# Embedding lookups by scan and by gather: table slices split through PSUM beside the scan, and nine tiles of a field copied row by row by two queues

**Profile.** One profiled execution on the slowest core, in us unless ns is written; L12 is line 12 of the kernel. 1 busy time (PEld: TensorE's weight loads), 2 busy tenths in 40 slices (PEclk: granted clock), 3 DMA queues, 4 the chain that ended last, 5 costly groups with the idle time before them and its releaser, 6 DMA issues.

```text
span 522.6 us, 6035 instructions
## 1 busy us (share of the span) xinstructions
PE 490.0 (94%) x2346; PEld 420.5 (80%) x2346; DVE 296.3 (57%) x322; ACT 68.3 (13%) x102; POOL 372.8 (71%) x385
## 2 busy tenths in 40 slices
PE   2999999998999999997999999997999999998986
PEld 2978888886888888886888888886888888887865
DVE  6585555558554455558554545567554455558540
ACT  4200000014000000013000000023000000014003
POOL 7777777777777777778777777777777777777300
PEclk9999999998999999998999999997999999998997
DMA  8973333338422333228533322339533333332200
GB/s 219 264 164 26 28 27 27 27 27 213 83 25 28 27 27 27 29 26 212 82 27 26 27 28 28 26 27 222 72 28 26 28 26 28 27 27 22 18 0 1
DMA packets 20863, 30.09 MB, mean 58 GB/s; under 512 B 8242, under 2 KB 10290, under 8 KB 20835
## 3 DMA queue, kind: packets, MB, share of 16 engines
q0 software_dynamic: 12160, 12.48, 28.6%
q1 hardware_dynamic: 8242, 16.95, 12.7%
q10 hardware_dynamic: 432, 0.29, 0.2%
HBM read 29.67 MB, written 0.01 MB: 57 GB/s over the span
## 4 chain that ended last, share of the span: by engine, by line
PE 84%; DVE 10%; issue 3%; DMA 1%; ACT 1%; SPq 0%; DVEq 0%; ACTq 0%
PE pick_ps L446 68%; PE h_ps L496 9%; DVE picked L308 4%; DVE low L287 4%; PE xt_ps L485 4%; PE h_ps L446 2%; DVE mask L296 1%; DMA table<-L_rec_sparse_tables_dram 1%; PE spread_ps L521 1%; PE spread_ps L436 1%; ACT xt L399 0%; ACT high L391 0%; ACT relu_h L404 0%; SPq L237 0%; SPq L228 0%
## 5 line engine op out<-in xcount | busy, mean ns | idle before, releaser
L251 POOL DMA_INDIRECT x<-L_rec_sparse_tables_dram,field_rows x320 | 308.4, 964 | 97.5 <-issue 97.2
L446 PE MATMUL pick_ps<-high,mask 128*128 128x448 f32 x924 | 349.7, 378 | 20.1 <-DVE picked L308 17.6
L446 PE MATMUL pick_ps<-low,mask 128*128 128x448 f32 x924 | 342.5, 371 | 0.0
L308 DVE TENSOR_TENSOR picked<-pick_ps,one_hot 128x448 f32<-128x448 f32 x132 | 112.4, 926 | 205.0 <-PE pick_ps L446 205.0
L446 PEld LDWEIGHTS pick_ps<-high,mask 128*128 128x128 f32 x924 | 176.9, 191 | 42.5 <-issue 23.0
L446 PEld LDWEIGHTS pick_ps<-low,mask 128*128 128x128 f32 x924 | 177.1, 192 | 13.3
L399 ACT COPY xt<-xt_ps 128x512 f32<-128x512 f32 (+1 forms) x59 | 33.3, 564 | 431.1 <-PE xt_ps L485 431.1
L316 DVE TENSOR_REDUCE x_kept<-picked 128x64 f32<-128x896 f32 x68 | 73.8, 1085 | 2.2
L296 DVE TENSOR_TENSOR mask<-spread_ps,held 128x896 fp32r<-128x896 f32 x68 | 73.3, 1080 | 0.0
L496 PE MATMUL h_ps<-xt,w 128*128 128x512 f32 (+1 forms) x118 | 61.5, 604 | 2.3 <-ACT xt L399 2.1
L485 PEld LDWEIGHTS xt_ps<-eye,x 128*128 128x128 f32 x176 | 21.9, 140 | 22.7 <-issue 22.7
(11 more groups left out here) (32 smaller groups left out, 55.3 us busy)
## 6 DMA issues: line engine op xcount, KB each, us to landing
table<-L_rec_sparse_tables_dram SPq DMA_DIRECT2D x35, 392.0 KB, 5.8
x<-L_rec_sparse_tables_dram,field_rows POOLq DMA_INDIRECT x320, 3.3
table<-L_rec_sparse_tables_dram SPq DMA_DIRECT2D x20, 52.5 KB, 8.4
w<-in_L_rec_W_dram SPq DMA_DIRECT2D x1, 896.0 KB, 12.7
table<-L_rec_sparse_tables_dram SPq DMA_DIRECT2D x15, 56.0 KB, 5.5
x_kept<-L_rec_sparse_tables_dram,field_rows POOLq DMA_INDIRECT x28, 3.4
x<-in_L_rec_user_emb_dram,pair_rows POOLq DMA_INDIRECT x16, 7.1
x<-in_L_rec_item_emb_dram,pair_rows POOLq DMA_INDIRECT x16, 7.1
```

The costliest lines, as they stand in the source:

```text
L251: nc.gpsimd.indirect_dma_start(out=to, out_offset=None, in_=source, in_offset=bass.IndirectOffsetOnAxis(ap=rows, axis=0), element_offset=o ...
L308: nc.vector.tensor_tensor(picked[n % 2][:, :, s].rearrange("p e s -> p s e"), banks_of(n)[k][:, :half].rearrange("p (s e) -> p s e", e=emb ...
L446: mm = nc.tensor.matmul(banks_of(n)[b][:, :half], mask[n % MASKS][:, k, :], part[:, k, b * half:(b + 1) * half], start=(k == 0 and part is ...
```

**Starting point.**

- median of three executions: 521.95 us (521.77 to 525.03)
- the profiled execution: 524.34 us, its span 522.6 us
- TensorE (PE) matmul busy: 490.0 us, 94%
- GpSimd (POOL) gathers, busy: 372.8 us, 71%
- VectorE (DVE) busy: 296.3 us, 57%
- ScalarE (ACT) busy: 68.3 us, 13%
- chain that ended last: PE 84%, DVE 10%, issue 3%
- a gather into the last chunks, issue to landing: 3.4 us (median)

**Computes.**

```python
ue = user_emb[user_ids]                       # 2048 rows of 64 floats, table of 125000 rows
ie = item_emb[item_ids]
se = vmap(lambda t, idx: t[idx])(sparse_tables, sparse_features)   # 26 fields, tables of 12500 rows
concat = concatenate([ue, ie, se.reshape(2048, -1)], axis=-1)      # 2048 x 1792
h = relu(concat @ W1 + b1)                    # hidden 128
return sigmoid(h @ W2 + b2)
```

**Change tried.** The four scanned tiles of field 21 are no longer scanned, so 64 lookups are scanned instead of 68. Of field 21, nine of 16 tiles are copied by plain copies of one row of 256 bytes, with the row's place read into a register first: six tiles (768 rows) by SP's queue, in shares of 16 behind its table loads, and three tiles (384 rows) by ScalarE's queue, eight behind each of 48 scans. The other seven tiles are gathered by GpSimd. The table slices pass through a ring of four, and the high and low parts through a ring of twelve: five slices of the next table are split beside scans of the present one and two at its last scan. For that ScalarE copies each slice, half by half, into the PSUM bank of the transposes, and VectorE subtracts from there. A scan now fills its first bank with seven slices and then its second, where it took both banks slice by slice. VectorE's order of work around a scan follows that. The ring of gathered chunks is three instead of four. The last four tiles get their relu and their product with W2 one by one.

```diff
-RING = 4
+RING = 3
...
-SCANS = [(25, 16), (24, 16), (23, 16), (22, 16), (21, 4)]
+SCANS = [25, 24, 23, 22]
+SINGLE_FIELD = 21
+SP_TILES, ACT_TILES = 6, 3
+SP_ROWS, ACT_ROWS = 16, 8
...
+LOADS = 4
+PARTS = 12
...
+    split_at = {}
+    for a in range(1, tables):
+        for k in range(SLICES):
+            ahead = k < PARTS - SLICES
+            split_at.setdefault((a - 1) * tiles + 5 + 2 * k if ahead else a * tiles - 1, []).append(a * SLICES + k)
+    copy_beside = [n for n in range(MASKS + 1, len(scan) - 8) if (n + 1) % tiles]
+    frees = {a * tiles + tiles - 1 for a in range(tables - 1)}
...
-        return [(f, t) for t in range(first, first + count) for f in fields_of(c) if (f, t) not in scan_at]
+        return [(f, t) for t in range(first, first + count) for f in fields_of(c)
+                if (f, t) not in scan_at and (f, t) not in singles]
...
+        behind = max(scans_for(*part), default=-1) + 1
+        if part[0] == (SINGLE_FIELD + 2) // per_chunk:
+            behind = max(behind, copy_beside[-1] + 1)
...
+    split_before = {j: SLICES + sum(len(i) for m, i in split_at.items() if m <= n) for n in range(len(scan)) for j in after[n]}
...
+        def row_copies(queue, which, at, count):
+            _, starts = nc.values_load_multi_w_load_instructions(
+                single_ids[0:1, at:at + count], [which], min_val=0, max_val=(sparse_vocab - 1) * row_bytes,
+                skip_runtime_bounds_check_because="VectorE has put them between the first and the last row")
+            for n, start in enumerate(starts, at):
+                t, p = n // P, n % P
+                queue.dma_start(place(SINGLE_FIELD, t)[p:p + 1, :].bitcast(U8),
+                                single_table[bass.ds(start, row_bytes)].rearrange("(a n) -> a n", a=1)).then_inc(copied[t], DMA_INC)
...
+            for i in range(tables * SLICES):
+                if i >= LOADS:
+                    sp.wait_ge(low_ready, 2 * (i - LOADS) + 2)
+                elif i == LOADS - 1:
+                    sp.wait_ge(tail_clear, 1)
+                for first, end, rows in load_parts(i % SLICES):
+                    sp.dma_start(table[i % LOADS][first:end, :rows * emb], table_rows(i, first, end, rows)).then_inc(table_loaded[i % LOADS], DMA_INC)
...
+                if i >= SLICES + LOADS - 1:
+                    sp.wait_ge(offsets_ready, 1)
+                    loads = range(SLICES + LOADS - 1, tables * SLICES)
+                    shares = P * SP_TILES // SP_ROWS
+                    early = shares * 3 // 4
+                    end = early * (i - loads[0] + 1) // len(loads) if i < loads[-1] else shares
+                    for n in range(early * (i - loads[0]) // len(loads), end):
+                        row_copies(sp, mybir.EngineType.SP, n * SP_ROWS, SP_ROWS)
...
-            def low_part(a, k):
-                dve.wait_ge(high_ready, a * SLICES + k + 1)
-                nc.vector.tensor_tensor(low[:, k, :], table[:, k, :], high[:, k, :], ALU.subtract).then_inc(low_ready, 1)
+            def low_part(i, h):
+                at = slice(h * half, (h + 1) * half)
+                dve.wait_ge(high_ready, i + 1)
+                dve.wait_ge(half_copied, 2 * i + h + 1)
+                nc.vector.tensor_tensor(low[i % PARTS][:, at], xt_ps[:, :half], high[i % PARTS][:, at], ALU.subtract).then_inc(low_ready, 1)
...
+            for n in range(MASKS, len(scan)):
+                if n > MASKS:
+                    select(n - 1, 1)
+                    add_up(n - 1)
+                    if n + 1 < len(scan):
+                        masks(n + 1)
+                if n in frees:
+                    select(n, 0)
+                    for i in split_at[n]:
+                        low_part(i, 0)
+                        low_part(i, 1)
+                elif n in split_at:
+                    low_part(split_at[n][0], 0)
+                    select(n, 0)
+                    low_part(split_at[n][0], 1)
+                else:
+                    select(n, 0)
+            select(len(scan) - 1, 1)
+            add_up(len(scan) - 1)
...
+            def split(i, jobs_moved):
+                act.wait_ge(table_loaded[i % LOADS], loaded(i))
+                if i >= PARTS:
+                    a, k = (i - PARTS) // SLICES, (i - PARTS) % SLICES
+                    if a == i // SLICES - 1:
+                        act.wait_ge(slice_used, a * (2 * SLICES - PARTS) + k + 1)
                     else:
-                        act.wait_ge(picked_ready, 2 * max(n for n, (b, _) in enumerate(scan) if b == a - 1) + 2)
-                nc.scalar.copy(high[:, k, :], table[:, k, :]).then_inc(high_ready, 1)
+                        act.wait_ge(picked_ready, 2 * (a + 1) * tiles)
+                nc.scalar.copy(high[i % PARTS][:], table[i % LOADS][:]).then_inc(high_ready, 1)
+                if jobs_moved > 0:
+                    act.wait_ge(moved, jobs_moved)
+                for h in range(2):
+                    if i > 0 or h > 0:
+                        act.wait_ge(low_ready, 2 * i + h)
+                    nc.scalar.copy(xt_ps[:, :half], table[i % LOADS][:, h * half:(h + 1) * half]).then_inc(half_copied, 1)
...
-                for j in after[n]:
...
+                for i in split_at.get(n, []):
+                    split(i, sum(len(js) for js in after[:n]))
+                if n in copy_beside:
+                    m = copy_beside.index(n)
+                    for at in range(copies * m // len(copy_beside), copies * (m + 1) // len(copy_beside)):
+                        act.wait_ge(offsets_ready, 1)
+                        row_copies(act, mybir.EngineType.Activation, P * SP_TILES + at * ACT_ROWS, ACT_ROWS)
...
+            def scan_slice(n, k, b):
+                i = scan[n][0] * SLICES + k
+                for part in (high, low):
+                    mm = nc.tensor.matmul(banks_of(n)[b][:, :half], mask[n % MASKS][:, k, :], part[i % PARTS][:, b * half:(b + 1) * half],
+                                          start=(k == 0 and part is high), stop=(k == SLICES - 1 and part is low))
+                return mm
...
             def scan_tile(n):
                 a, t = scan[n]
                 pe.wait_ge(mask_ready, n + 1)
-                for k in range(SLICES):
-                    if t == 0:
-                        pe.wait_ge(low_ready, a * SLICES + k + 1)
-                    scan_slice(n, k)
+                for b in range(2):
+                    pe.wait_ge(picked_read, 2 * read_place(n - 1 if n > FIRST else 0) + b + 1)
+                    for k in range(SLICES):
+                        if t == 0:
+                            pe.wait_ge(low_ready, 2 * (a * SLICES + k) + b + 1)
+                        mm = scan_slice(n, k, b)
+                        if k == SLICES - 1:
...
+                for f, t in singles:
+                    if f in fields_of(c) and first <= t < first + count:
+                        pe.wait_ge(copied[t], P * DMA_INC)
...
```

More of the change, by code:

```diff
@@ L12 @@
 U32 = mybir.dt.uint32
+U8 = mybir.dt.uint8
 P = 128
@@ L63, in rec_mlp @@
     assert 0 < in_last <= per_holder and REACH % 2 == 0 and half <= 512 and SLICES <= REACH
-    assert sorted(f for f, _ in SCANS) == list(range(lowest, fields)) and SCANS[0][1] > MASKS == FIRST + 1
+    assert sorted(SCANS) == list(range(lowest, fields)) and tiles > MASKS == FIRST + 1 == 4
+    assert LOADS == in_last // REACH + 1 and SLICES < PARTS < 2 * SLICES
+    assert SINGLE_FIELD == fields - SCANNED
     sparse_rows = sparse_tables.rearrange("f v e -> (f v) e")
-    scan = [(a, t) for a, (_, count) in enumerate(SCANS) for t in range(count)]
-    scan_at = {(SCANS[a][0], t): n for n, (a, t) in enumerate(scan)}
-    last_of_table = {n for n, (a, t) in enumerate(scan) if t == SCANS[a][1] - 1}
+    scan = [(a, t) for a in range(tables) for t in range(tiles)]
+    scan_at = {(SCANS[a], t): n for n, (a, t) in enumerate(scan)}
+    singles = [(SINGLE_FIELD, t) for t in range(SP_TILES + ACT_TILES)]
+    split_at = {}
[5 more added lines that the diff above has]
+    frees = {a * tiles + tiles - 1 for a in range(tables - 1)}
     def fields_of(c):
@@ L88, in rec_mlp @@
         count += len(gathers_for(*part))
-        ready.append((LEAD_US + GATHER_US * count if gathers_for(*part) else 0.0, max(scans_for(*part), default=-1) + 1, part))
+        behind = max(scans_for(*part), default=-1) + 1
+        if part[0] == (SINGLE_FIELD + 2) // per_chunk:
+            behind = max(behind, copy_beside[-1] + 1)
+        ready.append((LEAD_US + GATHER_US * count if gathers_for(*part) else 0.0, behind, part))
     jobs, after = [], [[] for _ in scan]
@@ L93, in rec_mlp @@
         now += SCAN_US
-        may = [r for r in ready if r[0] <= now and r[1] <= n and n >= FIRST - 1]
+        may = [r for r in ready if r[0] <= now and r[1] <= n and n >= FIRST and n not in frees]
         if may:
@@ L107, in rec_mlp @@
     closes = [max(js) for js in quad_jobs]
-    close_order = sorted(range(quads), key=lambda q: closes[q])
```

(143 more changed lines are left out.)

76 lines of the change are left out of this document (32 added, 44 removed).

**Outcome.** Change in run time: -7.2%.

The changed kernel takes 485.06 us (median of four executions, 484.66 to 485.79) against 521.86 us before (521.44 to 525.03); the ratio is 0.928, with a 95% interval of 0.925 to 0.932.

What follows compares the result with a forecast made beforehand. TensorE bounds the old kernel, GpSimd close behind; with TensorE's work ending near 483 us, GpSimd's last gather decides at 484. Landing and the short end give 494 us, plus 4 us margin: 498 us, range 489 to 530.

Steps and rivals of the forecast that it cites:

- TensorE bounds the kernel before: Old kernel, almost throughout: TensorE is busy 103.31 of 104 us between two table switches and 10.65 of 14 at one.
- its path falls to about 483 us: TensorE's work in the changed kernel: fewer scans, cheaper table switches and fewer waits on VectorE end it near 483 us.
- 23 us for four scans: TensorE's path: four scans at 5.68 us each are dropped, about 23 us gained.
- 12 for the switches: Table switches: three of four remain, with most of their splitting moved beside scans, 12 us gained on TensorE's path.
- 4 for waits: Scans: picking a bank's row while the other bank is filled removes a few TensorE waits on VectorE, some 4 us.
- The wait at a switch: Old kernel's four table switches: each costs TensorE some 3.3 us idle.
- a stretched scan: Old kernel's table switches: one scan at each takes 7.57 us against 5.68, costing 1.9 us.
- GpSimd's floor of 484 us for the last gather: GpSimd's path: 375 gathers instead of 380 at 0.95 + 0.30 us, so the last ends near 484 us, not 490.1.
- The end behind the last gather: Kernel's end: landing takes 3.4 us, then 6.3 us from the last transpose to the span's end, giving 494 us.
- Four us for TensorE not being quite free: Kernel's end: 4 us added to 494 us because TensorE would not be quite free by then, giving 498 us.
- Row copies fit: SP's and ScalarE's queues: SP's 768 rows take 340 us, from about 42 to 430; ScalarE's eight per scan 3.7 us.
- The way to a slower time: Row copies at 0.63 us each: SP needs 484 us, table loads come late, kernel about 535 us; chance of slower 0.20.

**Why the direction was right and the time 13 us too long.**

**The main cause of the 37 us.** Before, TensorE's work set the end (its last scan ended at 506.4 us, the last gather at 490.1). The change shortens TensorE's path by 48 us to the last scan, at 458.1 us, and GpSimd's gathers by 16 us to 474.1 us, and now the two meet within 2 us. In steps: the old kernel with 64 scans and nothing else took 504.6 us (17 us gained; GpSimd's 384 gathers then hold TensorE up at its end); with the rest of the change as well, but without row copies, 495.7 us (9 us more); with the row copies, 485.1 us (10.6 us more, for nine gathers less). The 9 us came through the gathers too: the last of the same 384 ended 8.7 us earlier, 7.7 by less stretching and 1.0 by an earlier start.

**TensorE bounds the kernel before, and its path falls to about 483 us: right.** The forecast summed 23 us for four scans, 12 for the switches, 4 for waits. With seven of GpSimd's gathers taken out of its way, the changed kernel took 483.4 us, which is TensorE's own end. The inner terms were less good: without four scans and one switch, the last scan ended 33 us earlier (506.4 to 473.3 us), in part because groups of the product with W1 then came behind the scans; the rest of the change brought 11 us more without row copies (to 462.3 us) and 15 with them (to 458.1). The wait at a switch was read off one of four: TensorE waited 2.1, 3.4, 3.3 and 1.9 us at them, 10.7 us together, and 1.45 us at each of three after the change. What the forecast took as a stretched scan, 1.9 us at each switch, is the clock. Behind each of the old waits the granted clock was 0.5 (1.2 GHz) for 3.4 us, at the third switch for 6.8, 17 us in all; in the changed kernel it stayed at 1.0 (2.4 GHz) from 17 us until TensorE waited for gathers at 474 us. An estimate of what the clock gave back is half of these 17 us, some 8 of the 48. With the same short waits it is not sure to stay up: without the row copies it was 0.5 once, for 3.4 us, behind such a switch.

**GpSimd's floor of 484 us for the last gather: wrong, and the main part of the miss.** The step took the old end, 490.1 us, and subtracted five gathers at the undisturbed 1.25 us each. It held that the change barely moves this floor, and read a row of 0.95 us as the price of all gathers. But twelve gathers at the four switches before, and several in the first 22 us, took up to 1.77 us: 11.6 us in all above the short price, 2.5 after. Less stretching gives 9.1 us, five gathers 6.2 and a start 0.8 us earlier: 16.1, and the last gather ended 16.0 us earlier.

**What stretched them.** Each long gather at a switch lay beside VectorE's subtract of two SBUF operands. At the last switch no further table is loaded, and the gathers were long all the same (1.55, 1.70, 1.70 us). With a sum of one SBUF operand in place of that subtract, as long and at the same place, the gathers of the old kernel fell back to 0.94 us and its last gather ended at 481.5 us. With the subtract of the changed kernel reading the table in SBUF again, gathers beside it took 1.32 us and the kernel 490.3 us. So the copy through PSUM, which looks like extra work for ScalarE (it is busy 90.0 us instead of 68.3), is worth 5.3 us of the result (5.0 by the spans of the two profiles). The Trainium skill (SBUF — State Buffer, "Who interferes with whom") states that a VectorE instruction with two SBUF inputs contends with a GpSimd instruction that reads SBUF, and one with a single SBUF input outside certain modes does not; the traces agree, with 1.70 against 0.94 us.

**The end behind the last gather: right in the sum.** Landing 3.4 us and a tail of 6.3 us were forecast behind the last gather's end, 9.7 together; 9.3 us were measured. The 3.4 us count from a gather's start, though: the last one landed 3.8 us after its start and 2.9 us after its end, and 6.4 us followed from the last transpose.

**Four us for TensorE not being quite free: not needed.** TensorE had the earlier pieces done and waited 2.5 us for the last gathers. With this the sum closes: 498 less 10 for the floor, 4 for this margin and 0.4 for the tail is 483.6, and the span was 483.4 us. The forecast was added up to the end of the span and given as the time, which was 1.9 us more in the profiled execution (485.3 us); span against span it was 15 us too long. Behind the two waits the granted clock was 0.5 (1.2 GHz): TensorE's last eight products took 1.9 us, where eight took 0.95 us a little earlier.

**Row copies fit: right.** The way to a slower time was a row at 0.63 us. With its register load a row took 0.40 to 0.48 us, SP ended at 435.9 us where 430 was forecast, and without any row copies the kernel was 10.6 us slower.

**What the splits beside the scans are worth beyond the gathers** was not measured. With 64 scans, the row copies and the old split at the switch, the kernel took 504.6 us, no less than with 64 scans alone: the last gather ended at 483.9 us, and TensorE, whose last scan ended at 481.9 us, was late. But in that run ScalarE's rows held up its casts at two switches, which cost TensorE 6.7 us there and which the change avoids. An estimate without this: with 64 scans alone the last scan ended at 473.3 us, and 21.4 us of work followed it in the run with rows, which puts TensorE's end near 495 us, against a span of 483.4 us after the change. So short gathers alone would probably not have given the result.

**What to carry to other kernels.**

A row of a busy engine gives the price of one instruction, not of all: before an engine's end is taken over as a floor, sum what its instructions took above their usual price, and look at what ran beside the long ones. If that is something the change moves, the floor moves too. Two paths close to each other have to be shortened together: taking seven more gathers out of the changed kernel made the last gather start 9.3 us earlier and the kernel only 1.7 us faster. An experiment that adds one part of a change to the old kernel can bring a cost of its own: the row copies, worth 10.6 us in the changed kernel, brought nothing in the old one with 64 scans, where ScalarE's rows stood in front of its casts.

**What the runs showed of the hardware.**

A gather issued by GpSimd takes 0.94 us beside VectorE work with one operand in PSUM or a sum over one SBUF operand, and up to 1.77 us in a run of subtracts with both operands in SBUF, though VectorE's own instruction keeps its length (0.62 us for 448 elements with the operand in SBUF or in PSUM; 1.08 us for 896 from SBUF). Of the gathers that touched such a subtract, 12 of 20 at the old kernel's switches and 15 of 49 beside subtracts of half a slice took over 1 us, and all of these had started while the subtract ran. A plain copy of one row of 256 bytes, its place taken from a register, costs its queue 0.40 to 0.48 us, about as much as the issue of a piece of a table (0.44 us, mean of 15 pieces of a table whose large ones are 392 KB). At each of the old kernel's four table switches, behind 1.9 to 3.4 us in which TensorE stood idle, its granted clock was 0.5 (1.2 GHz) for 3.4 to 6.8 us, and the scan's matmuls started 0.37 to 0.42 us apart instead of 0.20; with 64 scans it stayed at 1.0 (2.4 GHz) behind one such wait, of 2.1 us.
